# Setup transfers of a graph network kernel cut into 112 and 13 partitions, and two reorderings of the SyncE queue

## The diff under test

The loads of `dst` and `src` and each of the eight stores of `packed` become two transfers, one of partitions 0 to 111 and one of 112 to 124, and the waits count accordingly. The load of `tnext` and the stores of `lo_i` and `lo` are issued ahead of the eight edge stores. The key lists of windows 0 and 1 are issued ahead of the seven loads of `parts`.

```diff
+    QCUT = QR // 16 * 16
...
-                sp.dma_start(dst_rows, dst.rearrange("(q n) -> q n", q=QR)).then_inc(s_dst, 16)
-                sp.dma_start(src_rows, src.rearrange("(q n) -> q n", q=QR)).then_inc(s_src, 16)
+                for to, rows_of, loaded in ((dst_rows, dst, s_dst), (src_rows, src, s_src)):
+                    for a, z in ((0, QCUT), (QCUT, QR)):
+                        sp.dma_start(to[a:z, :], rows_of.rearrange("(q n) -> q n", q=QR)[a:z, :]).then_inc(loaded, 16)
...
+                sp.wait_ge(s_min_st, 32)
+                sp.dma_start(tnext, mins_dram.rearrange("a b -> (a b)")[1:TILES + 1].rearrange(
+                    "(q g) -> q g", g=TQ)).then_inc(s_next, 16)
+
+                sp.wait_ge(s_lo, 1)
+                sp.dma_start(bases_dram, lo_i[:, :]).then_inc(s_lo_st, 16)
+                sp.dma_start(lows_dram, lo[:, :]).then_inc(s_lo_st, 16)
                 sp.wait_ge(s_packed, 2)
                 for i in range(SHIFTS):
                     at = i * REGION * P + (P - i * GRAIN)
-                    sp.dma_start(edges[at:at + EDGES].rearrange("(q n) -> q n", q=QR), packed).then_inc(s_rows, 16)
-                sp.wait_ge(s_min_st, 32)
-                sp.dma_start(tnext, ...
-
-                sp.wait_ge(s_lo, 1)
-                sp.dma_start(bases_dram, lo_i[:, :]).then_inc(s_lo_st, 16)
-                sp.dma_start(lows_dram, lo[:, :]).then_inc(s_lo_st, 16)
+                    for a, z in ((0, QCUT), (QCUT, QR)):
+                        sp.dma_start(edges[at:at + EDGES].rearrange("(q n) -> q n", q=QR)[a:z, :],
+                                     packed[a:z, :]).then_inc(s_rows, 16)
...
-                def fused_window(ws, w, r0, i):
+                def load_keys(ws, w, i):
                     o = ws % 2
                     if ws >= 2:
                         sp.wait_ge(s_keys, w * 2)
...
+                def fused_window(ws, w, r0, i):
+                    if ws >= 2:
+                        load_keys(ws, w, i)
                     if ws >= 1:
-                        store_counts(1 - o, w - 1)
+                        store_counts(1 - ws % 2, w - 1)
...
                         if stage == 1:
+                            sp.wait_ge(s_lists, 16)
+                            load_keys(0, 0, 0)
+                            load_keys(1, 1, 0)
                             for h in range(PIECES):
                                 load_parts(h, 0)
-                            sp.wait_ge(s_lists, 16)
                             build_loops(sp, fused_window)
...
-                pool.wait_ge(s_rows, 16 * 2 * SHIFTS)
+                pool.wait_ge(s_rows, 16 * 3 * SHIFTS)
...
-                act.wait_ge(s_dst, 16)
+                act.wait_ge(s_dst, 32)
...
```

More of the change, by code:

```diff
@@ L561, in _ @@
                 sp.dma_start(mins_dram[QR:QR + 1, :], big[:, :]).then_inc(s_min_st, 16)
-                sp.wait_ge(s_packed, 2)
-                for i in range(SHIFTS):
-                    at = i * REGION * P + (P - i * GRAIN)
-                    sp.dma_start(edges[at:at + EDGES].rearrange("(q n) -> q n", q=QR), packed).then_inc(s_rows, 16)
                 sp.wait_ge(s_min_st, 32)
@@ L573, in _ @@
                 sp.dma_start(lows_dram, lo[:, :]).then_inc(s_lo_st, 16)
+                sp.wait_ge(s_packed, 2)
+                for i in range(SHIFTS):
+                    at = i * REGION * P + (P - i * GRAIN)
+                    for a, z in ((0, QCUT), (QCUT, QR)):
+                        sp.dma_start(edges[at:at + EDGES].rearrange("(q n) -> q n", q=QR)[a:z, :],
+                                     packed[a:z, :]).then_inc(s_rows, 16)
                 sp.wait_ge(s_lo_st, 32)
@@ L1040, in _ @@
                 words = packed.bitcast(i16).rearrange("q (n c) -> q n c", c=2)
-                act.wait_ge(s_dst, 16)
+                act.wait_ge(s_dst, 32)
                 nc.scalar.copy(words[:, :, 1], dst_rows).then_inc(s_packed, 1)
-                act.wait_ge(s_src, 16)
+                act.wait_ge(s_src, 32)
                 nc.scalar.copy(words[:, :, 0], src_rows).then_inc(s_packed, 1)
@@ L1314, in _ @@
                 dve.sem_inc(s_xused, SLOTS)
-                dve.wait_ge(s_dst, 16)
+                dve.wait_ge(s_dst, 32)
                 nc.vector.tensor_copy(dst_f, dst_rows).then_inc(s_dstf, 1)
@@ L1347, in _ @@
                                         ALU.subtract).then_inc(s_rel, 1)
-                dve.wait_ge(s_src, 16)
+                dve.wait_ge(s_src, 32)
                 dve.wait_ge(s_packed, 2)
```

## What the kernel has to compute

```python
edge_index = jnp.stack([src, dst])          # 2 x 400000 int32, dst sorted
h = jnp.maximum(layernorm(x), 0.0)
h = h @ lin_w.T + lin_b
for i in range(3):
    m = h @ weight[i]
    agg = segment_sum(m[src], dst, num_segments=12500)
    h = gru_cell(agg, h, w_ih, w_hh, b_ih, b_hh)
out = x + h
```

## Where the time went without the edit

| | before |
|---|---|
| time, median of 3 | 4722.07 us |
| the profiled execution's own time | 4727.89 us |
| its span in the trace | 4726.2 us |
| PE busy | 4150.7 us, 88% of the span |
| PE busy from 0 to 33 us, 33 to 137 us, 137 to 235 us | 1.18, 31.22, 22.22 us |
| PE busy from 235 to 399 us, 399 to 437 us | 98.67, 0.00 us |
| PE busy from 437 to 2100 us, 2100 us to the end | 1520.65, 2476.76 us |
| share of the 16 DMA engines busy, 33 to 137 us | 0.36, at 138 GB/s |
| the same, 399 to 437 us | 1.04, at 298 GB/s |

### Profiler output for the unedited kernel

The page is one execution under the profiler, slowest core; times in us unless marked ns, Lnnn a source line. Parts: engine busy times, 40 slices in busy tenths (PEclk is TensorE's granted clock), DMA queues, the critical chain, the costliest instruction groups (busy, mean ns, idle before and its releaser), DMA issues.

```text
span 4726.2 us, 86815 instructions
## 1 busy us (share of the span) xinstructions
PE 4150.7 (88%) x29913; PEld 2791.5 (59%) x29913; DVE 2276.1 (48%) x4771; ACT 1106.4 (23%) x2235; POOL 2931.5 (62%) x2905
## 2 busy tenths in 40 slices
PE   2163789988899999998879999999987999999998
PEld 1131345555566666666656666666664676667666
DVE  2365999887777566565812322222231222222223
ACT  4141123333344444444500111111110000000001
POOL 3301776888866555550077777777756777777776
PEclk9956999999999999999989999999998999999999
DMA  3154233444454455454498878787859888778785
GB/s 138 60 155 134 70 103 117 141 142 142 147 174 167 171 180 188 174 177 144 133 297 245 245 237 243 236 242 230 246 170 292 243 245 237 235 236 240 226 243 170
DMA packets 389352, 899.74 MB, mean 190 GB/s; under 512 B 93465, under 2 KB 242586, under 8 KB 381094
## 3 DMA queue, kind: packets, MB, share of 16 engines
q1 hardware_dynamic: 193032, 555.11, 34.3%
q0 software_dynamic: 133968, 275.85, 21.8%
q10 hardware_dynamic: 62000, 64.02, 4.8%
HBM read 660.96 MB, written 233.75 MB: 189 GB/s over the span
## 4 chain that ended last, share of the span: by engine, by line
PE 69%; DVE 12%; issue 5%; DMA 4%; SPq 4%; POOL 3%; ACT 2%; ACTq 1%; DVEq 1%; POOLq 0%
PE pair L916 32%; PE ps_misc L872 15%; PE sums L860 8%; PE pair L892 7%; DVE oh_s L1590 5%; POOL rows_s L751 2%; DVE ol_s L1590 2%; PE pair L935 2%; PE pair L936 2%; SPq L648 1%; SPq L566 1%; DMA rows_s<-table,idx 1%; DMA onehot_s<-mins_dram 1%; SPq L603 1%; PE pair L939 1%
## 5 line engine op out<-in xcount | busy, mean ns | idle before, releaser
L751 POOL DMA_INDIRECT rows_s<-table,idx x2700 | 2837.8, 1051 | 1513.7 <-issue 803.9
L916 PE MATMUL pair<-parts_s,win_s 128*128 128x384 bf16 x9800 | 1693.8, 330 | 28.0 <-DMA win_s<-counts 28.0
L916 PEld LDWEIGHTS pair<-parts_s,win_s 128*128 128x128 bf16 x9800 | 961.2, 99 | 637.6 <-DMA win_s<-counts 30.6
L892 PE MATMUL pair<-oh_s,ol_s 128*128 128x392 bf16 (+1 forms) x4286 | 711.5, 300 | 163.3 <-DVE oh_s L1590 147.4
L1590 DVE TENSOR_TENSOR oh_s<-iota_w,keys 128x1568 bf16<-128x1568 f16 (+2 forms) x751 | 818.0, 1089 | 0.0
L1537 DVE TENSOR_TENSOR aggT<-aggT,sums 128x128 f32 x540 | 154.1, 285 | 1073.7 <-PE sums L860 1031.7
L860 PE MATMUL sums<-onehot_s,rows_s 128*128 128x128 bf16 x8100 | 550.9, 221 | 112.5 <-DMA rows_s<-table,idx 79.5
L892 PEld LDWEIGHTS pair<-oh_s,ol_s 128*128 128x128 bf16 x4286 | 376.4, 98 | 401.7 <-DVE oh_s L1590 171.3
L860 PEld LDWEIGHTS sums<-onehot_s,rows_s 128*128 128x128 bf16 x8100 | 504.5, 99 | 182.8 <-issue 94.1
L1590 DVE TENSOR_TENSOR ol_s<-iota_w,keys 128x512 bf16<-128x512 f16 (+3 forms) x751 | 402.3, 536 | 316.1 <-PE pair L892 311.9
L1130 ACT CAST win_s<-pair 128x784 bf16<-128x784 f32 x400 | 313.4, 814 | 622.7 <-PE pair L892 622.7
(11 more groups left out here) (175 smaller groups left out, 2111.4 us busy)
## 6 DMA issues: line engine op xcount, KB each, us to landing
win_s<-counts SPq DMA_DIRECT2D x700, 448.0 KB, 5.0
counts<-win_s SPq DMA_DIRECT2D x25, 3136.0 KB
counts<-aggT SPq DMA_DIRECT2D x25, 3136.0 KB
rows_s<-table,idx POOLq DMA_INDIRECT x2700
parts_s<-table SPq DMA_DIRECT2D x21, 1344.0 KB, 14.3
oh_s<-state ACTq DMA_DIRECT2D x150, 125.0 KB, 2.5
table<-raw ACTq DMA_DIRECT2D x100, 187.5 KB
edge_rows<-win_s SPq DMA_DIRECT2D x8, 1562.5 KB
```

Source lines behind the costliest of these rows:

```text
L751: pool.indirect_dma_start(rows[:, k, j, :], None, table, bass.IndirectOffsetOnAxis(ap=idx[:, k, j:j + 1], axis=0)).then_inc(s_got[k], 16)
L892: t = nc.tensor.matmul(pair[m % 2][:, j * 512 + at:j * 512 + at + n], ol_s[:, buf, q, :], oh_s[:, buf, q * n:(q + 1) * n], start=first, st ...
L916: t = nc.tensor.matmul(bank[:, 0:PARTS * P], window[:, b, :], parts[:, b, :], start=(b == 0), stop=(b == BLOCKS - 1))
```

## On the chip

The kernel now needs 1.5% less time.

The changed kernel takes 4649.2 us (median of 4 runs, 4646.35 to 4656.04) against 4723.32 us for the kernel before in the same comparison: ratio 0.9846, 95% interval 0.9829 to 0.9863, or 74.1 us less. The profiled execution took 4646.62 us with a span of 4644.9 us, 81.3 us less than the 4726.2 us of before; it is one of the shorter executions of the changed kernel, while the profiled one of before (4727.89 us) is longer than the median there.

What follows compares the result with a forecast made beforehand. SyncE's queue was taken to set the pace in setup and first-layer start, VectorE in the windows behind. Setup 54 us plus keys 30 us made 84 us: 4722 - 84 = 4638 us, range 4620 to 4668 us.

Steps and rivals of the forecast that it cites:

- 54 us: Setup: 41 us from the slot gather starting sooner plus 13 us from an earlier dst load and mins store.
- Keys first, 30 us: Start of first layer: keys issued ahead of the parts land near 406 us, as VectorE's memset ends; 30 us saved.
- The feared give-back: First layer: GpSimd's gathers set the pace and parts land late, giving the second gain back; no separate chance given.
- 41 us saved by order alone: Setup: with edge stores no longer mattering, the search remains and the slot gather starts near 107 us, not 147.65 us.
- Stores of 4 to 6.5 us, ended near 70 us and off the path: Setup edge stores: the 112-row part uses all engines, a whole store takes 4 to 6.5 us; they end near 70 us.
- `dst` 10 us sooner, and the mins with it, 13 us in the sum: Setup: dst load lands some 10 us sooner, the mins store follows 10 to 17 us sooner; 13 us taken.
- the forecast's middle: Setup, before the search: 13 us, taken as the middle of the mins store's 10 to 17 us gain.
- strongest rival: Setup: edge stores on all sixteen engines hold up the search's indirect loads; at worst about 4725 us; no separate chance.

## Looking back

### Why the prediction was right in its size, and wrong in some of its steps

The main cause of the measured 74.1 us: VectorE's first key copy of the first layer starts 79.9 us sooner (357.19 us against 437.08 us), and the rest of the kernel runs as before (4287.7 us against 4289.1 us). About 48 us of it come from the setup, where the loads and stores of 125 rows are cut into 112 and 13 (the eight stores land after some 51 us in place of 104.5 us), and about 31 us from the early keys. With both splits undone the kernel took 4684.34 us; with the keys put back behind the parts it took 4677.84 us; with the small transfers of the setup put back behind the split edge stores it took 4645.93 us, as fast as with the full change.

- **The forecast.** It named 4638 us in a range of 4620 to 4668 us; measured were 4649.2 us. Of its sum of 84 us, 54 us were to come from the setup and 30 us from the keys; the traces show 48.2 and 31.3 us.

- **Keys first, 30 us: right.** The keys had queued behind seven loads of the table. Put back there alone, VectorE's start moved from 357.19 to 388.48 us and the span by 31.4 us. The feared give-back, that GpSimd's row gathers set the length of the layer, did not come: from the first key copy to the end all eight kernels need 4286.5 to 4291.7 us. Nor were the parts missed in the first layer, although they now arrive after the keys: the rest did not grow.

- **"41 us saved by order alone": wrong.** The forecast let the split stores end near 70 us, put the slot gather near 107 us, as the search for the tiles then asks, and booked the 41 us to the order: the small load of `tnext` ahead of the edge stores. But GpSimd's gather waits for all edge stores as well, and whole stores are nearly as late as `tnext` was (136.60 us). With the small transfers ahead and nothing split the gather started at 139.15 us, released by the edge stores: 8.5 us came of the order, not 41. With everything split, the loads too, and the small transfers behind the stores it started at 101.59 us: 46.1 us came without the order. What the forecast meant by its 41 us, stores split and small transfers first with the loads whole, measured 35.8 us (a start at 111.84 us). So the gain belongs to the splits, and it is luck that the sum did not suffer from the wrong account, since the change has both. The profile names one releaser of a wait, the last one; the next one stood right behind it.

- **Stores of 4 to 6.5 us, ended near 70 us and off the path: about right, and the main lever of the setup.** A whole store takes 13.1 us (104.5 us for eight, to landing). The split ones were issued in 35.84 us and landed some 51 us after the first issue, about 6.4 us each as an estimate, by about 75 us, with the DMA engines busy to 0.97 in place of 0.36. The forecast took its 6.5 us from the 27.87 us in which seven loads of 1,344 KB were issued, but that issue gives only 4.6 us for the 1,562 KB of a store. With the loads split too, splitting the stores moved the gather from 128.54 to 99.43 us, 29.1 us. That it is the number of engines, and not the number of transfers under way, is seen before the change: from 100 to 130 us, with all whole stores issued, the last of them not yet landed and beside them only transfers of 12 KB or less, the DMA engines were busy to 0.31 at 133 GB/s. The Trainium skill, page "DMA: Bandwidth & Descriptors", section "Why a DMA increments its semaphore by 16 and not by 1", says that a transfer runs on the largest number up to 16 of engines that divides the slowest dimension longer than 1 of its source and of its destination; worked out by this rule, as an estimate, that is 5 for 125 rows, 16 for 112 and 13 for 13. The trace agrees: 5 of 16 is 0.31.

- **`dst` 10 us sooner, and the mins with it, 13 us in the sum: about right in size (11.0 us), by another way.** `dst` was ready at 11.03 us instead of 17.30 us, 6.3 us sooner and not 10; no run separates why. And `dst` is not what the store of the mins waited for. In the kernel before:

```profile
13.21 10.86 SPq L550 DMA_DIRECT2D bih<-in_b_ih  x1
...
19.16 0.19 DVE L1320 COPY oh_s<-aggT 125x25 f32<-125x25 f32 x1
...
31.37 0.30 SPq L560 DMA_DIRECT2D mins_dram<-oh_s  x1
```

The mins, the first keys of the tiles, were ready at 19.35 us (the second row) and their store was issued at 31.37 us, because SyncE was still issuing small loads in front of it; one, of 1.5 KB, took 10.86 us to issue. In the changed kernel that load took 3.60 us to issue, the mins were ready at 13.07 us and their store was issued at 20.27 us, again as soon as the queue came to it. So splitting the large loads made the queue behind them move on, and the search began 11.0 us sooner. With these two loads alone back in one piece the small load took 10.86 us again, the gather started 12.4 us later and the kernel took 4659.93 us.

- **Where the setup lost 6 us of its 54.** The search began 2.0 us later than the forecast's middle (23.42 us, and not 21.45 us). The first search, from its first load to its answer, took 37.8 us (23.42 to 61.18 us) in place of 32.3 us (34.45 to 66.71 us), 5.5 us more: its small loads share the DMA engines with the stores. With the stores held back until it was answered it took 30.7 us. The forecast named this contention as its strongest rival, and had it at nothing in the sum. From these answers to the gather it took 38.3 us where the forecast reckoned 40.3 us, which gave 2 us back.

- **The order of the small transfers is worth next to nothing once the stores are split.** With the old order and all splits the kernel took 4645.93 us, ratio 0.9837 against 0.9846 for the full change, intervals overlapping. VectorE then waits 5.78 us for `tnext`, up to 71.20 us, while the second search is on its way until 91.23 us anyway. The 67.92 us of idle time before this load in the kernel before was thus a sign of the whole stores in front of it, and not a cost that the order alone could remove.

- **What stays open.** The medians differ by 74.1 us, the profiled spans by 81.3 us. The profiled execution of the kernel before, at 4727.89 us, lies 4.6 us above its median, and that of the changed kernel, at 4646.62 us, 2.6 us below its own, which makes up the difference. What the longer executions of a kernel spend (the changed one's four spread from 4646.35 to 4656.04 us) is not in a trace here. No run cuts the 125 rows elsewhere, so that 112 and 13 are the best cut is not shown.

### What to carry to other kernels

Where the DMA engines are busy to only a third although transfers are queued, look at the row count of these transfers: here 112 and 13 rows in place of 125 took a 1.6 MB store from 13.1 us to about 6.4 us. It also lets the queue behind them move: the search started 11.0 us sooner. Before crediting a reordering with the wait that the profile names, list everything else the next step waits for and when each would be ready; the second-latest of them caps the gain (8.5 us here, not 41). Do not take the time to issue transfers for the time to land them: the sixteen stores were issued in 35.84 us and landed after some 51 us. And put the small transfer that starts the next stage ahead of the large ones that are only needed later: for the keys that gave 31 us here, and nothing behind it took it back.

### What the runs showed of the hardware that was not expected

Spreading the stores over all DMA engines makes them quicker and slows other traffic: the first 19 search loads, from the first of them to their answer, took 37.8 to 40.9 us in the four kernels with split stores beside them, 32.3 to 33.9 us in the three with whole ones, and 30.7 us in the one with none. For the stores it made little difference which search ran beside them: issued from 53.59 us, under the second search, they landed near 107 us, some 54 us later, against some 51 us beside the first search. So in the one run that held the stores back until the first search was answered, 7.6 us were gained there, but the stores ended after the second search and the gather started 7.8 us later.

SyncE's queue is held up by large transfers in front of it even where the next one is tiny: the load of a bias of 1.5 KB took 10.86 us to issue with the loads of `dst` and `src` in one piece, and 3.60 us with them in two. Behind the eight whole edge stores the load of `tnext`, 12.2 KB, took 14.27 us to issue; issued ahead of the split ones it took 0.25 us.
